# A graph attention layer: buckets of 106 nodes in place of 98, crowded buckets computed anew, transfers in two parts

**Profiler page.** How to read it: one execution, slowest core, us unless ns; L and a number is a source line. 1 busy time by engine, 2 the same in 40 slices (tenths; PEclk the granted TensorE clock), 3 DMA queues, 4 the chain that set the end, 5 groups by cost and what they waited for, 6 DMA issues and landing times.

```text
span 962.2 us, 26821 instructions
## 1 busy us (share of the span) xinstructions
PE 865.5 (90%) x6056; PEld 732.8 (76%) x6056; DVE 889.6 (92%) x3111; ACT 804.2 (84%) x2450; POOL 668.8 (70%) x964
## 2 busy tenths in 40 slices
PE   4999999999965999998999999999999999999997
PEld 1677777777754888877888878888887888888886
DVE  8999999999988899999999989999999888888887
ACT  2999999999993888888888888888888888888885
POOL 3766666666623777777777777777777777777772
PEclk9999999999995999999999999999999999999998
DMA  3788888888853566666666666666666666666663
GB/s 116 245 295 291 285 298 284 295 288 292 297 216 117 143 177 174 168 169 173 170 172 167 165 172 170 168 171 168 171 170 166 181 173 175 172 173 174 171 176 95
DMA packets 199471, 188.60 MB, mean 196 GB/s; under 512 B 21585, under 2 KB 172489, under 8 KB 199415
## 3 DMA queue, kind: packets, MB, share of 16 engines
q1 hardware_dynamic: 183063, 154.43, 51.9%
q0 software_dynamic: 16352, 33.52, 14.6%
HBM read 110.98 MB, written 76.89 MB: 195 GB/s over the span
## 4 chain that ended last, share of the span: by engine, by line
issue 29%; POOL 23%; PE 22%; DVE 10%; ACT 9%; DMA 5%; POOLq 0%; ACTq 0%; DVEq 0%
POOL a_h L920 23%; PE p_q L785 7%; PE p_rank L741 6%; DMA a_h<-h_rows,a_idx 5%; ACT n_h L705 3%; ACT n_q L694 3%; PE p_hT L773 2%; PE p_tab L762 2%; PE p_rank L1103 1%; ACT a_off L1043 1%; ACT n_hT L689 1%; DVE t_left L844 1%; PE p_q L1076 1%; DVE t_slots L841 1%; PE p_tab L1094 1%
## 5 line engine op out<-in xcount | busy, mean ns | idle before, releaser
L920 POOL DMA_INDIRECT a_h<-h_rows,a_idx x495 | 475.7, 961 | 150.9 <-issue 143.5
L1037 ACT ACTIVATE a_T<-p_tab 128x512 f32<-128x512 f32 x256 | 152.8, 597 | 64.9 <-PE p_tab L1097 53.9
L1076 PEld LDWEIGHTS p_q<-a_res,a_hot 128*98 128x98 f32 x1024 | 139.4, 165 | 35.2 <-DVE a_mean L991 9.7
L1076 PE MATMUL p_q<-a_res,a_hot 128*98 128x132 f32 x1024 | 159.2, 278 | 7.7 <-DVE a_res L997 5.5
L1043 ACT ACTIVATE a_off<-iota_f,place_col 128x98 f32<-128x98 f32 x512 | 161.9, 367 | 4.8 <-DVE place_col L938 4.8
L705 ACT ACTIVATE n_h<-n_x,n_bias,n_rstd 128x128 f32<-128x128 f32 (+1 forms) x392 | 160.3, 481 | 0.4 <-POOL n_bias L594 0.4
L1086 PE MATMUL p_hT<-a_q,a_T 98*128 98x128 f32 x1024 | 157.2, 276 | 0.7 <-ACT a_T L1037 0.7
L1094 PE MATMUL p_tab<-ident,a_h 128*128 128x128 f32 x512 | 104.8, 286 | 45.6 <-DMA a_h<-h_rows,a_idx 33.3
L1086 PEld LDWEIGHTS p_hT<-a_q,a_T 98*128 98x128 f32 x1024 | 136.1, 192 | 1.6 <-ACT a_T L1037 1.1
L1103 PE MATMUL p_rank<-kv_w,a_T 128*128 128x256 f32 x512 | 132.6, 382 | 0.0
L1103 PE MATMUL p_tab<-kv_w,a_T 128*128 128x256 f32 x512 | 131.7, 380 | 0.0
(11 more groups left out here) (124 smaller groups left out, 1541.2 us busy)
## 6 DMA issues: line engine op xcount, KB each, us to landing
a_q<-q_rows SPq DMA_DIRECT2D x256, 98.0 KB
a_x<-in_x SPq DMA_DIRECT2D x255, 98.0 KB
out<-a_out SPq DMA_DIRECT2D x255, 98.0 KB
n_x<-in_x SPq DMA_DIRECT2D x48, 512.0 KB, 4.2
h_rows<-n_h SPq DMA_DIRECT2D x48, 512.0 KB, 5.0
q_rows<-n_q SPq DMA_DIRECT2D x48, 512.0 KB, 5.7
a_h<-h_rows,a_idx POOLq DMA_INDIRECT x495
n_x<-in_x SPq DMA_DIRECT2D x1, 384.0 KB
```

What stands on the lines that cost most here:

```text
L920: pool.indirect_dma_start(a_h[:, b, j, :], None, h_dram, bass.IndirectOffsetOnAxis(ap=columns_now[:, at + j:at + j + 1], axis=0)).then_inc ...
L1037: act.activation(a_T[:, bh % 2].rearrange("p a b -> p (a b)"), p_aT[bh % 2][:], ACT.Relu).then_inc(sa_Tc, 1)
L1076: last = pe.matmul(p_sum[0:BUCKET, j * W:(j + 1) * W], a_hot[:, bp, j, :], a_res[:, c, j, :], start=True, stop=True)
```

**Old kernel.**

| | before |
|---|---|
| time, median of 3 runs | 963.84 us (962.52 to 965.04) |
| profiled execution, its own time | 963.9 us |
| span of the profile | 962.2 us |
| busy share PE / PEld / DVE / ACT / POOL | 90 / 76 / 92 / 84 / 70% |
| granted TensorE clock, mean | 0.985 of full speed |
| transfers of q, x, out | 98.0 KB each, about 256 of each |
| queue of SyncE, share of 16 DMA engines' span | 51.9% |
| queue of the gathers, the same | 14.6% |

**Task.**

```python
h = jnp.maximum(_layernorm(x, axis=-1), 0.0)
# _L0_gnn_ref(h, qW, kW, vW, rows=src, cols=dst):
rowEmb = embeds[rows]
colEmb = embeds[cols]
q = (rowEmb @ qW).reshape(-1, HEAD, head_dim)
k = (colEmb @ kW).reshape(-1, HEAD, head_dim)
v = (colEmb @ vW).reshape(-1, HEAD, head_dim)
att = jnp.einsum('ehd,ehd->eh', q, k)
att = jnp.clip(att, -10.0, 10.0)
expAtt = jnp.exp(att)
attNorm = jax.ops.segment_sum(expAtt, rows, num_segments=n_nodes)[rows]
att = expAtt / (attNorm + 1e-08)
res = (att[:, :, None] * v).reshape(-1, latdim)
out = jax.ops.segment_sum(res, rows, num_segments=n_nodes)
# and then
x = x + out
```

**Change tried.** A bucket is 106 nodes, so 472 buckets make 236 pairs. Up to eight buckets may be crowded, with 129 to 144 edges. Their numbers are found by VectorE and ScalarE (`t_flag`, `t_id`, `t_line`, `t_ids`), and the edges beyond 128 are sorted into a second table (`t_more`, `dst_more`, `place_more`) over 32 more pairs. Behind the pairs stand eight extra steps, one for each crowded bucket or for bucket 0 where fewer are crowded: one bucket with two gathers of 128 slots, whose two sums are accumulated; its rows of out are stored again, after all stores of the pairs have landed. With more than eight crowded buckets, more than 144 edges or the last bucket crowded, the general path runs. Every transfer of q, x and out by SyncE is split into rows 0 to 95 and rows 96 to 105 of its buckets. Besides what is shown, the diff declares the new tiles and semaphores, lets the general path share semaphores with the pairs, and adds an iota and two memsets.

```diff
@@ -41,7 +41,7 @@
 HEADS = 4
 LANES = 125
 EG = 8
-BUCKET = 98
+BUCKET = 106
 SLOTS = 128
...
@@ -55,9 +55,14 @@
     RB = 4
     FAR = 65536
 
-    NB = 512
-    NP = NB // 2
+    NB = -(-N // BUCKET)
+    MAIN = NB // 2
+    EXTRA = 8
+    NP = MAIN + EXTRA
     FIELDS = 4
+    COLS = 128 * FIELDS
+    MORE = 16
+    WIDE = BUCKET // 16 * 16
     PAIRS = EG // 2
     SPANS = (0, 16, 32, 49)
...
@@ -68,12 +73,11 @@
     GB = 4
     PIECE = 4096.0
     ROUNDS = SLOTS // 8
-    LOOPS = NP // DEEP
+    TOP = MAIN // DEEP - 1
     EARLY = 8
     SQUEEZE = (1, 5, 13, 21)
...
@@ -848,60 +880,123 @@
                 if r == ROUNDS // 2:
                     dve.wait_ge(st_last, 1)
                     dve.wait_ge(st_count, FIELDS)
+                    dve.tensor_scalar(t_flag[:], t_count[:], float(SLOTS), None, ALU.is_gt).then_inc(st_flag, 1)
                     dve.tensor_reduce(t_most[:], t_count[:], AX_X, ALU.max).then_inc(st_bad, 1)
+                    dve.wait_ge(s_idf, 1)
+                    dve.wait_ge(st_flag, 1)
+                    dve.tensor_tensor(t_id[:], t_flag[:], id_f[:], ALU.mult).then_inc(st_flag, 1)
+                    dve.tensor_reduce(t_many[:], t_flag[:], AX_X, ALU.add).then_inc(st_many, 1)
                     dve.wait_ge(st_bad, 1)
-                    dve.tensor_scalar(t_full[:], t_most[:], float(SLOTS), None, ALU.is_gt).then_inc(st_bad, 1)
+                    dve.tensor_scalar(t_full[:], t_most[:], float(SLOTS + MORE), None, ALU.is_gt).then_inc(st_bad, 1)
+                    dve.wait_ge(st_flag, 2)
+                    dve.tensor_reduce(t_far[:], t_id[:], AX_X, ALU.max).then_inc(st_flag, 1)
                     dve.wait_ge(st_bad, 2)
-                    dve.scalar_tensor_tensor(t_bad[:], t_last[:], 0.0, t_full[:], ALU.is_gt,
+                    dve.scalar_tensor_tensor(t_any[:], t_last[:], 0.0, t_full[:], ALU.is_gt,
                                              ALU.max).then_inc(st_bad, 1)
+                    dve.wait_ge(st_flag, 3)
+                    dve.wait_ge(st_bad, 3)
+                    dve.scalar_tensor_tensor(t_bad[:], t_far[:], NB - 0.5, t_any[:], ALU.is_gt,
+                                             ALU.max).then_inc(st_bad, 1)
+                    dve.wait_ge(st_many, 1)
+                    dve.wait_ge(st_bad, 4)
+                    dve.scalar_tensor_tensor(t_sum[:], t_bad[:], 1000.0, t_many[:], ALU.mult,
+                                             ALU.add).then_inc(st_bad, 1)
                 if r == ROUNDS - 3:
                     dve.wait_ge(st_badsum, 1)
-                    dve.tensor_scalar(over_i[:], p_rank[0:1, 0:1], 0.0, None, ALU.is_gt).then_inc(s_over, 1)
+                    dve.tensor_scalar(over_i[:], p_rank[0:1, 0:1], EXTRA + 0.5, None, ALU.is_gt).then_inc(s_over, 1)
 
         def table_tensor(pe):
-            pe.wait_ge(st_bad, 3)
-            pe.matmul(p_rank[:, 0:1], all_ones[:], t_bad[:], start=True, stop=True).then_inc(st_badsum, 1)
+            pe.wait_ge(st_flag, 2)
+            for f in range(FIELDS):
+                pe.matmul(p_rank[0:1, 512 + 128 * f:640 + 128 * f], t_id[:, f:f + 1], ident[:], start=True, stop=True)
+            pe.wait_ge(st_bad, 5)
+            pe.matmul(p_rank[:, 0:1], all_ones[:], t_sum[:], start=True, stop=True).then_inc(st_badsum, 1)
 
         def attend(eng, step, first=0, last=NP, pauses=()):
 
             for k in range(first, DEEP):
                 step(k // DEEP, k % DEEP)
-            edges = [1, *(edge for edge, _ in pauses), LOOPS - 1]
+            edges = [1, *(edge for edge, _ in pauses), TOP]
             for n, (lo, hi) in enumerate(zip(edges, edges[1:])):
                 if n:
                     pauses[n - 1][1](n)
                 with eng.Fori(lo, hi) as m:
                     for b in range(DEEP):
                         step(m, b)
-            for k in range(NP - DEEP, last):
+            for k in range(DEEP * TOP, last):
                 step(k // DEEP, k % DEEP)
 
         def two_buckets(dram, k):
             return dram[bass.ds(k * 2 * BUCKET, 2 * BUCKET)].rearrange("(j n) d -> n j d", j=2)
 
+        def extra(k):
+            return isinstance(k, int) and k >= MAIN
+
+        def uses(b, count):
+            return len(range(b, count, DEEP))
+
+        def crowded(eng, i):
+
+            return eng.value_load(ids_i[0:1, i:i + 1], min_val=0, max_val=NB - 2)
+
         def attend_sync(sp):
+            parts = (0, WIDE), (WIDE, BUCKET)
+
+            def one_bucket(dram, k):
+                if k == MAIN:
+                    sp.wait_ge(s_ids, 2)
+                return dram[bass.ds(crowded(sp, k - MAIN) * BUCKET, BUCKET)]
+
             def step(m, b):
                 mq, bq, kq = later(m, b, 5, DEEP)
                 if there(kq, NP):
                     need(sp, sa_qe, kq - DEEP + 1)
-                    sp.dma_start(a_q[:, bq], two_buckets(q_dram, kq)).then_inc(sa_q[bq], 16)
+                    if extra(kq):
+                        rows = one_bucket(q_dram, kq)
+                        for lo, hi in parts:
+                            sp.dma_start(a_q[lo:hi, bq, 0], rows[lo:hi]).then_inc(sa_q[bq], 16)
+                    else:
+                        for lo, hi in parts:
+                            sp.dma_start(a_q[lo:hi, bq], two_buckets(q_dram, kq)[lo:hi]).then_inc(sa_q[bq], 16)
                 mx, bx, kx = later(m, b, 2, DEEP)
                 if there(kx, NP):
                     need(sp, sa_out, kx - DEEP + 1)
-                    if isinstance(kx, int) and kx == NP - 1:
-                        sp.dma_start(a_x[0:TAIL, bx, 0, :], x[N - TAIL:N]).then_inc(sa_x[bx], 16)
+                    if extra(kx):
+                        rows = one_bucket(x, kx)
+                        for lo, hi in parts:
+                            sp.dma_start(a_x[lo:hi, bx, 0], rows[lo:hi]).then_inc(sa_x[bx], 16)
+                    elif isinstance(kx, int) and kx == MAIN - 1:
+                        at = 2 * BUCKET * kx
+                        sp.dma_start(a_x[0:WIDE, bx, 0], x[at:at + WIDE]).then_inc(sa_x[bx], 16)
+                        sp.dma_start(a_x[WIDE:BUCKET, bx, 0], x[at + WIDE:at + BUCKET]).then_inc(sa_x[bx], 16)
+                        sp.dma_start(a_x[0:SHARED, bx, 1], x[N - TAIL:N - TAIL + SHARED]).then_inc(sa_xtail, 16)
+                        sp.dma_start(a_x[SHARED:TAIL, bx, 1], x[N - TAIL + SHARED:N]).then_inc(sa_xtail, 16)
                     else:
-                        sp.dma_start(a_x[:, bx], two_buckets(x, kx)).then_inc(sa_x[bx], 16)
+                        for lo, hi in parts:
+                            sp.dma_start(a_x[lo:hi, bx], two_buckets(x, kx)[lo:hi]).then_inc(sa_x[bx], 16)
                 mo, bo, ko = later(m, b, -2, DEEP)
                 if there(ko, NP):
                     sp.wait_ge(sa_out, ko + 1)
-                    if isinstance(ko, int) and ko == NP - 1:
-                        sp.dma_start(out[N - TAIL:N], a_out[0:TAIL, bo, 0, :]).then_inc(sa_store[bo], 16)
+                    if extra(ko):
+                        if ko == MAIN:
+                            for n in range(DEEP):
+                                sp.wait_ge(sa_store[n], 32 * uses(n, MAIN))
+                        rows = one_bucket(out, ko)
+                        for lo, hi in parts:
+                            sp.dma_start(rows[lo:hi], a_out[lo:hi, bo, 0]).then_inc(sa_store[bo], 16)
+                    elif isinstance(ko, int) and ko == MAIN - 1:
+                        at = 2 * BUCKET * ko
+                        sp.dma_start(out[at:at + WIDE], a_out[0:WIDE, bo, 0]).then_inc(sa_store[bo], 16)
+                        sp.dma_start(out[at + WIDE:at + BUCKET], a_out[WIDE:BUCKET, bo, 0]).then_inc(sa_store[bo], 16)
+                        sp.dma_start(out[N - TAIL:N - TAIL + SHARED], a_out[0:SHARED, bo, 1]).then_inc(sa_outtail, 16)
+                        sp.dma_start(out[N - TAIL + SHARED:N], a_out[SHARED:TAIL, bo, 1]).then_inc(sa_outtail, 16)
                     else:
-                        sp.dma_start(two_buckets(out, ko), a_out[:, bo]).then_inc(sa_store[bo], 16)
+                        for lo, hi in parts:
+                            sp.dma_start(two_buckets(out, ko)[lo:hi], a_out[lo:hi, bo]).then_inc(sa_store[bo], 16)
             attend(sp, step, first=-5, last=NP + 2)
+            sp.wait_ge(sa_outtail, 32)
             for b in range(DEEP):
-                sp.wait_ge(sa_store[b], 16 * (NP // DEEP))
+                sp.wait_ge(sa_store[b], 32 * uses(b, NP))
 
         def attend_pool(pool):
...
@@ -915,8 +1010,6 @@
                     columns_now, at = a_idx[:, b], 0
                     hold(pool, sa_idx, k + 1 - DEEP)
                 for j in range(2):
-                    if isinstance(k, int) and 2 * k + j >= FILLED:
-                        continue
                     pool.indirect_dma_start(a_h[:, b, j, :], None, h_dram,
                                             bass.IndirectOffsetOnAxis(ap=columns_now[:, at + j:at + j + 1], axis=0)
...
```

(171 more changed lines are left out.)

**Predicted.** SyncE's issues were taken to bound the pairs: 236 x 2.69 = 635 us plus 24 for extra steps is 659 against 645, 14 more; with 3 at the start about 981, lowered to 974 us. Range 937 to 1008 us.

**Effect.** Change in run time: +12.6%.

The changed kernel takes 1086.13 us (median of 4 runs, 1084.57 to 1086.37) against 964.12 us in the same comparison: a ratio of 1.1264, interval 1.1245 to 1.1284. It is 122 us slower. The forecast was 974 us with a range to 1008 us.

A forecast was written before the change was run, and what follows sets the result against it.

The forecast's parts named there:

- The limit before the change, GpSimd's gathers at 2.51 us a pair, and 23 gathers less: Stage of node pairs: GpSimd sets the pace, 1.25 us a gather; 488 gathers instead of 511 are worth 29 us.
- SyncE becomes the limit: Stage of node pairs: with three more issues SyncE needs 2.69 us a pair, more than GpSimd's 2.51; slower had chance 0.54.
- A further issue costs 0.35 us: SyncE's transfers in the pairs: each of three more issues costs 0.35 us, together 1.05 us a pair.
- SyncE's own work before the change, 1.64 us a pair: SyncE in the stage of pairs: 2.52 us a pair less 0.88 us of waiting for a_out leaves 1.64 us.
- The forecast's 2.69 us a pair: SyncE in the stage of pairs after the change: 1.64 us of own work plus 1.05 us for three more issues.
- An extra step costs 3 us: Behind the pairs: eight extra steps at 3 us each add 24 us.
- 5 us for register loads and the wait for stores: Ahead of the extra steps: register loads and the wait for the stores add an estimated 5 us.
- its sum for a hidden SyncE: Whole kernel if GpSimd stays the limit: 964 - 29 + 8 = 943 us.
- the sum for SyncE as the limit: Whole kernel: 635 us of pairs plus 24 of extra steps against 645; with 3 us at the start about 981 us.
- Some small issues may be cheaper: SyncE's second parts: some may issue in under 0.35 us, so the likeliest time was put at 974 us, below 981.
- Small operations ahead of the first pair, 3 us: Ahead of the first pair: small operations add an estimated 3 us to the path.
- The other side that the forecast named: Stage of pairs: second parts issue in under 0.28 us, 23 gathers are saved in full, 943 us; faster had chance 0.41.

**Why the prediction missed.**

The main cause of the measured outcome is SyncE. The change splits each of the three transfers of a pair in two, so that SyncE issues six; in its loop these take 3.12 us a pair, more than the 2.51 us of GpSimd's two gathers, and SyncE becomes the engine that every other waits for. With the second parts left out of the changed kernel it took 936.1 us in place of 1086.1: they cost 150 us. In the kernel before, the split alone (96 and 2 rows) cost 92.5 us. What the change was to save was there: with three transfers a pair, rows 96 to 105 left out, the wider buckets took 0.9718 of the time before. The forecast said slower, with a chance of 0.54, and put the change at 10 us where it was 122.

Point by point:

- **The limit before the change, GpSimd's gathers at 2.51 us a pair, and 23 gathers less: right.** With three issues a pair the changed kernel ran at 2.53 us a pair and ended 27 us earlier than before, extra steps included.
- **SyncE becomes the limit: right, and the mechanism of the forecast.** Its waits from 500 to 900 us fell from 133.1 to 5.6 us. The Trainium skill, Perfetto Trace Analysis, "What DMA-bound means", lists an issuing sequencer whose track is solid with DMA slices as one kind of DMA-bound. This trace agrees in the main: the six issues fill 2.24 us of each 3.12, register work nearly all of the rest, and the DMA engines themselves are 54% busy. The Trainium skill, DMA: Bandwidth & Descriptors, "Issuing engines are not separate DMA queues", calls the time to start a transfer usually small beside the transfer; here it is the limit, and the measurement decides.
- **A further issue costs 0.35 us: wrong, and this is the step that failed.** The forecast took the duration of an issue, a little above the 0.30 us of a short store, though its own rows had issues start 0.42 us apart, and it charged no register work to the second parts. Measured, SyncE's work without its waits went from 1.68 to 3.08 us a pair, so the three new issues cost 1.40 us and not 1.05. Two things make the difference, each worth about 0.2 us a pair by these spacings. A second part starts 0.41 us behind the first one even where only a move into a register stands between them. And it starts 0.53 us behind where it computes an address of its own, which 15 of the 24 second parts in SyncE's loop over eight pairs do: the trace has 29 register instructions besides these moves among 24 issues before, and 44 among 48 after. With the register work gone, SyncE's loop unrolled, six issues took 2.40 us and the kernel 956.6 us. Had the forecast used 3.12 us a pair, its pairs would have taken 236 x 3.12 = 736 us in place of 635.
- **SyncE's own work before the change, 1.64 us a pair: a small misreading.** The 133.1 us of waiting fell on 151 waits but on 158 pairs, which is 0.84 us a pair and not 0.88, and leaves 1.68 us of work. The forecast's 2.69 us a pair and the measured 3.12 differ by this 0.04, by the 0.35 of the three issues and by the 0.04 that SyncE still waits.
- **An extra step costs 3 us: wrong by half.** Without the eight steps the kernel took 1037.8 us, so they cost 48 us, 6.0 each and not 3. They were priced at about what two gathers cost GpSimd; but SyncE pays for them. It loads the bucket's number from memory ahead of each of q, x and out and issues nothing for 0.97 to 1.38 us each time, 25 us in all or 1.05 each, beside six issues a step, of which two take about 0.88 us together: 3 x 1.05 + 3 x 0.88 = 5.8 us. The forecast had put 5 us for register loads and the wait for stores into its sum for a hidden SyncE, and left them out of the sum for SyncE as the limit. This was seen in the gaps; no run took the loads away alone.
- **"Some small issues may be cheaper", the last step down from 981 to 974 us: wrong in direction.** Its reason was that a small part may issue in less than 0.35 us. A part of 10 rows does, in 0.29 to 0.34 us, but the next issue starts 0.41 us or more behind the one before all the same, and the time was above 981 us, not below.
- **Small operations ahead of the first pair, 3 us: none.** The first gather starts at 300.59 us after and at 300.48 us before.

The sum closes with the measured terms: 20 pairs fewer at 2.52 us are 50 us less; 216 pairs of SyncE's loop at 0.60 us more are 130; the extra steps are 48. That makes 128 us more, where 122 were measured.

The other side that the forecast named, SyncE hidden and 943 us, has a near relative that was run: with SyncE's program unrolled the changed kernel took 956.6 us, 0.9941 of the time before. There the six issues just fit under GpSimd's pace (2.40 us against 2.51), and the extra steps use up most of what the 20 fewer pairs save.

The split cannot simply be left out at this width. With each transfer of 106 rows in one part the kernel took 2339 us, 8.6 us a pair, and SyncE's queue gave work to 2.3 DMA engines out of 16. The Trainium skill, DMA: Bandwidth & Descriptors, the section on why a DMA increments its semaphore by 16, takes the largest number up to 16 that divides the slowest dimension as the number of engines: 2 for 106, 16 for 96. With 2.3 engines' worth of work and 8.6 us a pair the trace agrees; which engines did the work is not shown. So the width of the bucket and the number of issues are one decision, and this change paid for an awkward width with twice the issues.

**What to carry to other kernels.**

Give the queue-issuing engine a row of its own in the budget of a loop. What it does in a period, less its waits, divided by its issues, prices one more issue with its register work; here it gives 1.68 / 3 = 0.56 us, a little above the 0.47 measured. The bare duration of an issue, 0.35 us, is too low. Before a transfer is split, compare that price with the engine's wait in the same period; here 0.84 us of slack met 1.40 us of new work. An extra step at the end of a loop is to be priced on every engine, and a register loaded from memory on an issuing engine has a price, here about 1 us each.

**What the runs showed of the hardware that I had not expected.**

- Issues of transfers by SyncE stand 0.40 us apart back to back with constant addresses, and 0.52 us apart in a loop whose addresses and waited-for values are registers (3.12 us for six). In that loop the issue of q's 10 x 2 rows takes 0.31 us and that of its 96 x 2 rows 0.34; a second part of 2 x 2 rows takes 0.27 us on average where one of 10 x 2 takes 0.32. With the loop unrolled the issues of 10 x 2 rows take 0.40 us and those of 96 x 2 rows 0.33; why the short ones are the longer there stays open.
- A register loaded from memory ahead of an issue costs SyncE about 1.0 us in which it issues nothing, in the changed kernel and with its loop unrolled. With three transfers a pair in place of six the same gap was 0.78 us (median of 24), and the load in it 0.27 us in place of 0.47. Why the load was shorter there stays open.
- Three transfers of 106 x 2 rows of 512 bytes take 8.6 us, with each issue lasting 2.3 to 2.9 us.
